# Attention stage of a five-stage decoder kernel: output products interleaved in halves, query turns placed behind the first scores, context-key rope on GpSimd

**Trace summary.** One profiled execution on the slowest core, in us unless ns is written; L12 is line 12 of the kernel. 1 busy time (PEld: TensorE's weight loads), 2 busy tenths in 40 slices (PEclk: granted clock), 3 DMA queues, 4 the chain that ended last, 5 costly groups with the idle time before them and its releaser, 6 DMA issues.

```text
span 1209.8 us, 14641 instructions
## 1 busy us (share of the span) xinstructions
PE 1031.3 (85%) x4522; PEld 676.2 (56%) x4522; DVE 754.6 (62%) x1725; ACT 621.8 (51%) x1584; POOL 496.8 (41%) x725
## 2 busy tenths in 40 slices
PE   7798878787787899888899989998999899996980
PEld 2446556666444447653466646664666556663860
DVE  3688989894788113788477557655675567434335
ACT  6776868890554311334676356644574466410430
POOL 3966756682044741032423362235232532035450
PEclk9758888998887999998999999998999999989995
DMA  3142322230990000100000000000000000004963
GB/s 111 38 146 59 120 65 75 67 110 25 358 276 1 1 1 0 33 1 1 1 1 1 1 1 1 1 1 0 1 1 1 0 1 1 1 0 167 302 211 104
DMA packets 36766, 69.10 MB, mean 57 GB/s; under 512 B 3849, under 2 KB 21261, under 8 KB 35921
## 3 DMA queue, kind: packets, MB, share of 16 engines
q1 hardware_dynamic: 34432, 63.96, 16.8%
q0 software_dynamic: 2256, 4.21, 1.0%
HBM read 58.69 MB, written 17.72 MB: 63 GB/s over the span
## 4 chain that ended last, share of the span: by engine, by line
PE 37%; DVE 23%; issue 7%; DMA 4%; ACT 4%; POOL 4%; SPq 0%; POOLq 0%; DVEq 0%
PE psum L1012 6%; PE psum L1036 5%; PE psum L776 5%; PE psum L942 5%; PE psum L908 4%; DVE arena L1926 4%; DMA rows_to<-arena 3%; DVE arena L1937 3%; PE psum L1025 3%; PE psum L784 2%; ACT arena L1330 2%; POOL arena L2221 2%; DVE arena L1762 2%; DVE arena L1905 2%; DVE arena L1899 2%
## 5 line engine op out<-in xcount | busy, mean ns | idle before, releaser
L2221 POOL TENSOR_TENSOR arena<-arena 128x1024 f32<-128x1024 f32 x64 | 151.7, 2388 | 68.4 <-DVE arena L1723 39.4
L2264 POOL TENSOR_TENSOR arena<-arena 128x512 f32<-128x512 f32 x48 | 52.7, 1099 | 252.4 <-DVE arena L1905 252.1
L1926 DVE TENSOR_REDUCE arena<-psum 128x1 f32<-128x512 f32 x128 | 87.9, 687 | 63.5 <-PE psum L1012 63.4
L1036 PE MATMUL psum<-arena 128*128 128x256 f32 x512 | 122.2, 380 | 5.6 <-ACT arena L1520 5.6
L1012 PE MATMUL psum<-arena 128*128 128x512 f32 x256 | 125.4, 616 | 0.0
L1036 PEld LDWEIGHTS psum<-arena 128*128 128x128 f32 x512 | 96.3, 189 | 45.0 <-issue 26.9
L1520 ACT ACTIVATE arena<-psum 128x512 f32<-128x512 f32 x128 | 74.2, 598 | 60.5 <-PE psum L1025 58.7
L1723 DVE TENSOR_TENSOR_SCAN arena<-arena,psum 128x1024 f32<-128x1024 f32 x39 | 87.9, 2275 | 24.1 <-PE psum L629 17.7
L1505 ACT ACTIVATE arena<-psum,arena 128x512 f32<-128x512 f32 x128 | 98.6, 781 | 7.9 <-DVE arena L1928 7.8
L1899 DVE TENSOR_TENSOR arena<-arena 128x512 f32<-128x512 f32 x48 | 33.9, 706 | 93.5 <-issue 38.7
L1025 PE MATMUL psum<-arena 128*128 128x128 f32 x512 | 75.7, 278 | 16.3 <-DVE arena L1937 12.4
(11 more groups left out here) (282 smaller groups left out, 2224.0 us busy)
## 6 DMA issues: line engine op xcount, KB each, us to landing
arena<-bc_rows SPq DMA_DIRECT2D x64, 256.0 KB, 3.3
arena<-experts_of SPq DMA_DIRECT2D x31, 384.0 KB, 4.2
experts_of<-in_moe SPq DMA_DIRECT2D x3, 2048.0 KB, 22.7
arena<-in_attn SPq DMA_DIRECT2D x1, 5408.0 KB, 25.2
rows_of<-arena SPq DMA_DIRECT2D x1, 3983.5 KB, 42.0
arena<-in_ffn SPq DMA_DIRECT2D x1, 3136.0 KB, 10.7
arena<-in_in SPq DMA_DIRECT2D x4, 512.0 KB, 5.5
arena<-in_ctx SPq DMA_DIRECT2D x1, 2048.0 KB, 9.6
```

The lines of the kernel that those rows point to most:

```text
L1036: mm = pe.matmul(psum[:, 6, 0:L], v[:, (h // 4) * HD:(h // 4 + 1) * HD], PT5[:, kt, :], start=(kt == 0), stop=(kt == KT - 1))
L1926: step(dve.tensor_reduce(nmax[:, g % 4:g % 4 + 1], bank(2 * (h % 2) + m), AX.X, ALU.max, negate=True))
L2221: pool.tensor_tensor(HC[:, it % 3, :].rearrange("p (m t) -> p m t", m=2), H[:, it % 3, :].rearrange("p (m t) -> p m t", m=2), CB[:, it % 4 ...
```

**Timings so far.**

| | us |
|---|---|
| median of 3 timed runs (lowest, highest) | 1206.16 (1204.53, 1210.3) |
| the profiled execution's own time | 1211.62 |
| span of its trace | 1209.8 |
| TensorE matmuls busy | 1031.3 (85%) |
| VectorE busy | 754.6 (62%) |
| ScalarE busy | 621.8 (51%) |
| GpSimd busy | 496.8 (41%) |
| mean granted TensorE clock, share of full speed | 0.916 |

**Reference program.**

```python
# stage five; H = 16 query heads, KVH = 4 key heads, HD = 128, B = 4
q = _rms_norm((x @ Wq.T).reshape(B, 256, H, HD), q_norm_w).transpose(0, 2, 1, 3)
kv_in = jnp.concatenate([context, x], axis=1)                # 512 rows
k = _rms_norm((kv_in @ Wk.T).reshape(B, 512, KVH, HD), k_norm_w).transpose(0, 2, 1, 3)
v = (kv_in @ Wv.T).reshape(B, 512, KVH, HD).transpose(0, 2, 1, 3)
q = _rope(q, draft_positions); k = _rope(k, all_positions)   # t*cos + rotate_half(t)*sin
k, v = repeat(k, 4), repeat(v, 4)
probs = softmax(q @ k^T * SCALE)
x = layernorm(x + (probs @ v).reshape(B, 256, H * HD) @ Wo.T)
```

**Modification.** Five edits, all in stage five. (1) An output product can be made in two halves of eight heads; only the second half signals. In batches 1 to 3 the halves stand between projections 4 to 7, where whole products stood after projections 2 and 3. (2) `turn(6)` and `turn(7)` go behind `scores(0)` and `scores(1)`, and the waits of these two are divided. (3) ScalarE's copies of the values and of turn 7 move to fit: turn 7 is copied after the first two exponentials. (4) VectorE no longer makes the products of the context keys' rope at heads 12 and 13; GpSimd makes the three products and the sum. (5) GpSimd waits for its own tables of the next batch.

```diff
 # TensorE
-                    def output(m):
+                    def output(m, half=None):
...
-                        if m == 0:
+                        if m == 0 and half != 1:
                             pe.wait_ge(S["at_copied"], QH * b)
                             pe.wait_ge(S["p5_ready"], 2 * QH * b)
-                        for h in range(QH):
+                        for h in range(QH) if half is None else range(half * QH // 2, (half + 1) * QH // 2):
...
-                        mm.then_inc(S["out_ps"], 1)
+                        if half != 0:
+                            mm.then_inc(S["out_ps"], 1)
...
                         project(7)
-                        turn(6)
-                        turn(7)
                     else:
                         project(2)
-                        output(0)
                         turn(0)
                         project(3)
                         turn(1)
-                        output(1)
+                        output(0, 0)
+                        project(4)
+                        output(0, 1)
                         turn(2)
-                        project(4)
+                        project(5)
+                        output(1, 0)
                         turn(3)
-                        project(5)
+                        project(6)
+                        output(1, 1)
+                        turn(4)
                         values(2)
+                        project(7)
+                        turn(5)
                         values(3)
-                        turn(4)
-                        project(6)
-                        turn(5)
-                        project(7)
-                        turn(6)
-                        turn(7)
...
-                        if h == 0:
+                        if b > 0 and h == 0:
+                            pe.wait_ge(S["x_added"], 4 * NT + 2 * b)
+                        if b == 0 and h < 2:
+                            pe.wait_ge(S["v_copied"], KT)
+                        if b > 0 and h == 1:
                             pe.wait_ge(S["v_copied"], KT + CTXT_TILES * b)
-                            if b > 0:
-                                pe.wait_ge(S["x_added"], 4 * NT + 2 * b)
...
                     scores(0)
+                    turn(6)
                     scores(1)
+                    turn(7)
 # ScalarE, batch 0
-                            turn(n - 1)
+                            if n < 7:
+                                turn(n - 1)
                         values(2, 0)
                         values(3, 1)
 # ScalarE, batches 1 to 3
                         for n in range(3, EARLY):
                             project(n)
+                            if n == EARLY - 1:
+                                values(0, 2)
                             square(b, n)
-                            if n == 6:
-                                values(0, 2)
-                                values(1, 3)
                             turn(n - 2)
-                        turn(EARLY - 2)
-                    turn(EARLY - 1)
+                        values(1, 3)
+                    turn(EARLY - 2)
...
                     probs(0)
+                    turn(EARLY - 1)
 # VectorE
-                        if b > 0 and n < CTXT_TILES:
-                            raw5 = KC[:, 2 * (b - 1) + n, :]
...
-                        if h in (12, 13) and b + 1 < B:
-                            rope(b + 1, h - 12)
 # GpSimd
-                        pool.wait_ge(S["t1_ready"], 3 * (g + 1))
+                        if b > 0 and n < CTXT_TILES:
+                            raw = KC[:, 2 * (b - 1) + n, :]
+                            pool.wait_ge(S["tr_ps"], g - 1)
+                            pool.wait_ge(S["rope_sum"], g)
+                            step(pool.tensor_tensor(RT1[:, n % 2, :].rearrange("p (h d) -> p h d", h=4),
+                                                    raw.rearrange("p (h d) -> p h d", h=4),
+                                                    KCOS[:, n, :].unsqueeze(1).broadcast_to([P, 4, HD]), ALU.mult))
+                            for i in range(2):
+                                step(pool.tensor_tensor(RT2.rearrange("p (h i f) -> p h i f", h=4, i=2)[:, :, i, :],
+                                                        raw.rearrange("p (h i f) -> p h i f", h=4, i=2)[:, :, 1 - i, :],
+                                                        KSIN[:, n, i * ROPE:(i + 1) * ROPE].unsqueeze(1)
+                                                        .broadcast_to([P, 4, ROPE]), ALU.mult))
+                        else:
+                            pool.wait_ge(S["t1_ready"], 3 * key_tiles(b, n))
                         pool.tensor_tensor(RT1[:, n % 2, :], RT1[:, n % 2, :], RT2, ALU.add).then_inc(S["rope_sum"], 1)
...
                             tables(b + 1)
+                            pool.wait_ge(S["table_ready"], b + 2)
```

More of the change, by code:

```diff
@@ L1880, in cross2, with rope @@
                 for b in range(B):
-                    def rope(b, n):
+                    def rope(n):
                         g = 12 * b + n
@@ L1890, in rope @@
                         dve.wait_ge(S["table_ready"], b + 1)
-                        if b > 0 and n < CTXT_TILES:
-                            raw5 = KC[:, 2 * (b - 1) + n, :]
-                            dve.wait_ge(S["fill_copied"], FILLS)
-                        else:
-                            dve.wait_ge(S["kq_copied"], key_tiles(b, n))
+                        dve.wait_ge(S["kq_copied"], key_tiles(b, n))
                         raw = raw5.rearrange("p (h i f) -> p h i f", h=4, i=2)
@@ L1909, in cross2 @@
                     for n in range(0 if b == 0 else CTXT_TILES, EARLY):
-                        rope(b, n)
+                        rope(n)
                         if b == 0 and n == 0:
@@ L1950, in cross2 @@
                         if h % 2 == 1 and EARLY + h // 2 < 12:
-                            rope(b, EARLY + h // 2)
+                            rope(EARLY + h // 2)
                         if h == 3 and b > 0:
```

**Estimate beforehand.** TensorE was taken to set the pace between softmax parts: 25.6 us to the product's end plus 16.4 make 42.0 against 41.7 per boundary. With softmax losses, 0 to 4 us slower, centre 1.5: 1207.5 us, range 1197 to 1216.

**Effect.** Slower: a run takes 0.67% more time than it did.

The changed kernel took 1217.56 us (median of 5, 1215.11 to 1220.15) against 1209.77 us of the kernel before in the same comparison (median of 5, 1204.53 to 1210.31): a ratio of 1.0067, 95% interval 1.0036 to 1.0099. It is slower by about 8 us, and the forecast of 1207.5 with a range up to 1216 missed it. The kernel before stood at 1206.16 us when the forecast was made (3 runs); here its median is 3.6 us higher, so 3.6 of the 10.1 us between forecast and measurement are the base, and the rest is the change.

A forecast was written before the change was run, and what follows sets the result against it.

The forecast's parts named there:

- A new wait of about 3.8 us ahead of turn 4, tied to the add: Between softmax parts, turn 4 stands behind output product 1, whose add VectorE makes ahead of rope 4: about 3.8 us.
- The product was to end 25.6 us after the boundary's start: TensorE from 678.93: five projections at 1.7 us, four turns, both products at 7.0 each, and the wait ahead of turn 3.
- the wait ahead of turn 3: TensorE between softmax parts, before output product 1 ends: about 1.2 us of waiting.
- From the product's end 16.4 us to the first turned probabilities, 42.0 us in all: Sum 4 at 3.8, sum 5 at 5.7, root to 11.1, sum 6 at 12.2, rope 7 to 13.0, maximum, then 3.4 us.
- From the first maximum to the first turned probabilities: Last term of the boundary chain, after rope 7 at 13.0 us: 3.4 us, ending at 16.4.
- The scores were to be ready when rope 7 was: At the boundary's end the first maximum follows rope 7 at 13.0 us, with no wait for scores counted.
- Rope 7: GpSimd's rope behind the sum of tile 6, forecast to end 13.0 us after the product's end, ahead of the first maximum.
- The waits ahead of turns 6 and 7 go away: Scores, values and projection 7 cover GpSimd's 5.4 us square root, removing TensorE's waits there, 2.16 us ahead of turn 6.
- Batch 0 gains little: Lead of batch 0: little gain, because its scores still wait for ScalarE's copies of the values; no size given.
- GpSimd beside the softmax costs nothing to 1 us per boundary: Softmax part: VectorE gives up two ropes, GpSimd works about 2.3 us longer per tile; 0 to 1 us lost per boundary.
- The comparison for all three boundaries was the first one, 41.7 us: Stretch from second tile's projection at 678.93 to first turned probabilities at 720.58, 41.7 us before, set against 42.0 after.

**Why the prediction was wrong.**

The measured loss of 8 us (ratio 1.0067, interval 1.0036 to 1.0099) comes from one place in VectorE's order. The change moves the last half of output product 1 to the place right ahead of turn 4, and VectorE, which runs in order, has the add of that product ahead of ropes 4 and 5. Turn 4 therefore waits 4.03 us at each of the three boundaries (4.03, 4.04, 4.04 in the trace after), TensorE's clock falls behind the wait, and GpSimd's square root, which the first maximum also hangs on, begins later. With only the add moved behind rope 5, the wait is gone and the kernel takes 1196.83 us, 0.9912 of the time before; with the products whole and early instead, it takes 1196.00 us, 0.9897. Both kernels keep the rest of the change.

Point by point:

- **A new wait of about 3.8 us ahead of turn 4, tied to the add.** Right: 4.03 us. The product was to end 25.6 us after the boundary's start, and ended after 25.7 (677.58 to 703.28); the wait ahead of turn 3 was to be 1.2 us and was 1.13.
- **From the product's end 16.4 us to the first turned probabilities, 42.0 us in all.** This is the step that failed: it took 17.7, 19.0 and 18.0 us, and the boundaries 43.42, 44.69 and 43.66 us. The forecast followed GpSimd and VectorE: the sums of tiles 4 and 5, the square root, the sum of tile 6, rope 7 to 13.0 us, then at once the first maximum, and 3.4 us more. Three terms were too small:
  - From the first maximum to the first turned probabilities: 4.03 us in each boundary (716.97 to 721.00 in the first) instead of 3.4, which the kernel before shows (717.17 to 720.58). The first turned probabilities now wait for ScalarE's copy of turn 7, which the change has put behind the first two exponentials: in the first boundary it ends at 720.95, and the scaled probabilities were ready at 720.54. The three stretches together are 1.9 us longer than forecast.
  - The scores were to be ready when rope 7 was. The first maximum waited for them 0.34 and 1.50 us in the first two boundaries, 1.9 us in all. TensorE was late because its clock fell: turn 4 to turn 5 took 5.39, 6.64 and 5.63 us with a granted clock of 0.72, 0.58 and 0.70 of full speed, against 3.87 us at 1.00 where the later add had taken the wait away. The forecast had no term for this, although the trace before had shown the same thing: behind the two waits ahead of turns 6 and 7 its eight score passes took 4.64, 5.59 and 6.09 us, against 3.60 in batch 0.
  - Rope 7 ended after 13.35, 13.46 and 13.90 us instead of 13.0, 1.7 us in all (in the third boundary GpSimd's sum of tile 5 took 1.61 us in the place of 1.09).
- **What the lower clock cost.** On TensorE 1.5, 2.8 and 1.8 us, 6.1 us together, but not all of it lay on the path: in the first and the third boundary GpSimd and VectorE were hardly ahead of the scores. About 2 us of the three boundaries is an estimate from the waits ahead of the first maximum; no run had the wait without the lower clock. The Trainium skill, "TensorE: Matmul & The Clock Gate", section "What's actually happening", says that the throttled state is the default and that activity releases it. By that rule a wait can cost twice on TensorE, once in itself and once behind it; the trace agrees, with 4.03 us idle and 1.5 to 2.8 us of slower products after it.
- **The waits ahead of turns 6 and 7 go away.** Right. By the runs this part of the change, with the values and copies that go with it, is worth about 14 us by itself: 0.9897 with it against 1.0011 with the rope's move alone. The forecast saw the gain and let the new wait cancel it; the halves, with their wait and what follows it, cost about 21 us, more than the gain.
- **Batch 0 gains little.** It lost a little: the stretch up to its first turned probabilities grew from 53.99 to 54.44 us, and from projection 7 on it takes 11.37 us (584.30 to 595.67) against 10.10 us (586.99 to 597.09). Its scores do wait for ScalarE's copies of the values, as forecast, for 2.96 us. Behind the scores ScalarE's copy of turn 6 and a table load of 1.28 us stand one after the other, and the first turned probabilities wait 1.96 us for the copy of turn 7, which comes behind two exponentials. Only the traces show this; no run took it apart.
- **GpSimd beside the softmax costs nothing to 1 us per boundary.** Right: 0.75 to 0.79 us in the traces when the rope alone was moved, and a ratio of 1.0011 (0.9987 to 1.0035) for the whole kernel. GpSimd works 16.7 us more over the six tiles, 2.8 us for each, where 2.3 was taken.
- **The comparison for all three boundaries was the first one, 41.7 us.** The others were 42.39 and 42.88 us before, so this step understated the time before, and so overstated the loss, by 1.8 us in all.
- **The base.** The 1207.5 us were counted from 1206.16 us, the median of 3 runs of the kernel before. In the comparison that kernel took 1209.77 us, which puts 3.6 us of the miss outside the change.

The wait that the forecast named is the cause of the loss, and the time behind it was too short: 0 to 4 us slower was forecast, with 1.5 in the middle, and 7.8 were measured. In the two traces stage five as a whole is 6.2 us longer, 4.9 of that in the boundaries. The interval of the timed ratio, 1.0036 to 1.0099, is 4.4 to 12 us and holds both this and the 7.8 us between the medians.

**What to carry to other kernels.**

When work is moved on one in-order engine, look up who consumes it and what stands behind the consumer in that engine's own order: an add of 0.4 us in the wrong place held up the ropes behind it and cost more than the reordering gained. Splitting a long product to fill gaps needs its consumer moved with it, and here no gain could be measured even then: 0.9912 of the time before with the halves and the add behind rope 5, 0.9897 with whole products. A wait on TensorE of a few microseconds can make the products behind it slower as well; charge them as far as they lie on the path. The trace before usually holds the rows that price them. Where two chains meet, as TensorE's scores and GpSimd's square root do at the first maximum, sum both.

**What the runs showed of the hardware.**

The clock fell behind waits that were short. In the kernel before, one of 2.16 us and one of 1.93 us with a 0.66 us turn between them were enough: the next turn took 1.11 us in the place of 0.60, and the window of the first scores had a granted clock of 0.76, then 0.69 and 0.64 in the other two boundaries. Single waits left it at 1.00: one of 1.55 us, ahead of turn 3 in the kernel with the add behind rope 5, and even one of 2.87 us, ahead of turn 7 in batch 0 of the kernel before, where the eight score passes behind it took 3.60 us (2.96 us ahead of the first scores in the changed kernel, also at 1.00). So the length of one wait alone didn't decide it here. The size of the loss varies between equal places of one execution: 1.5, 2.8 and 1.8 us behind nearly equal waits of 4.03 us.

VectorE's scaling of the probabilities (L1937, a tensor by a scalar) takes 0.49 us alone and up to 1.28 us while GpSimd works beside it, here on its scale of the keys (L2286, behind the rope sum L2275) during the last heads of batch 0 of the changed kernel; L1026 is the turn of the probabilities:

```profile
664.92 1.04 POOL L2286 TENSOR_TENSOR arena<-arena 128x512 f32<-128x512 f32 x1
664.97 1.28 DVE L1937 TENSOR_SCALAR arena<-arena 128x512 f32<-128x512 f32 x1
...
666.30 0.66 PE L1026 MATMUL psum<-arena 128*128 128x128 f32 x4 [1.47 <-DVE arena L1937]
```

The two start 0.05 us apart, VectorE's ends at 666.25, and TensorE waits 1.47 us for it. The Trainium skill, "SBUF — State Buffer", section "SBUF: two separate sides", says that the port pair which VectorE and GpSimd share is an exclusive lock, not a split of bandwidth: of two instructions that need it, the one that starts first holds it to its end. The rows agree: GpSimd's instruction keeps its usual 1.04 us, and VectorE's grows by 0.79 us.
